# Slices of the norm scan placed among the tiles of the V projection

## The chip, the cores and the metric

The kernel runs on all 8 cores of one Trainium2 chip. Each core computes half of the rows of one of four batches (2048 of 4096), with the keys and values of the whole batch, and no core talks to another. The metric is the device time of the slowest core in microseconds.

## The reference

A transformer layer: differential attention with rotary embedding, then a feed-forward part with two gated experts, each behind a layer norm with a residual. What this case touches is the first half, q and k after rope and v, and the softmax:

```python
    q = rope((x @ Wq).reshape(b, s, 2 * H, hd)) * scaling   # in short
    k = rope((x @ Wk).reshape(b, s, 2 * NUM_KV_HEADS, hd))
    v = (x @ Wv).reshape(b, s, NUM_KV_HEADS, 2 * hd)
    scores = jnp.einsum('bhqd,bhkd->bhqk', q, k)
    probs = jax.nn.softmax(scores.astype(jnp.float32), axis=-1)
    w = probs[:, :, 0] - lam * probs[:, :, 1]
    attn = jnp.einsum('bhqk,bhkd->bhqd', w, v)
    ...                                                     # rms norm, @ Wo, residual, experts
```

Here x is the layer-normed input, D = 1024, 4096 keys, 16 heads with two halves of 32 each.

## The kernel before

Every instruction is put by hand on one of five queues (T for TensorE, V for VectorE, A for ScalarE, P for GpSimd, DMA on the queues of SP or GpSimd). A queue runs in the order in which the program text issues to it, and each instruction carries the semaphore counts that it waits for. If an instruction waits, all behind it in its queue wait too.

The stages, one after another:

- **Q pass and K pass** (p2_pass, L340): for each tile of 128 tokens a layer norm, transposes on TensorE (L277) into trb, evacuation by ScalarE into hfmb (L283), 16 projection matmuls of 512 columns (project_tile, L298) into one of two buffers pp, rope on VectorE and GpSimd (L307 to L320), transposes back and evacuation into Qfm or Kfm. The K pass also writes the transposed input to DRAM (hfm_s). On TensorE the transposes of an earlier tile stand ahead of the projection of the current one.
- **V projection** (L436 to L455): wv is loaded and cast, then for each of 32 tiles hfmb is loaded back from hfm_s, projected by 16 matmuls into pp (two buffers), and copied into Vtm, half by VectorE (L448) and half by ScalarE (L451).
- **Norm scan** (norm_scan, L476 to L496): the softmax needs no row maximum, since an upper bound of the scores serves: the root of (largest squared column norm of Q times that of K). For each of 96 slices of 512 columns (8 x 4 of Qfm, 8 x 8 of Kfm) VectorE squares the slice into sqv (L481), TensorE sums it over the partitions with a vector of ones into psN (L484), VectorE takes the maximum (L488) and merges it into gmax (L491). sqv is one buffer, so a square waits for the matmul before it; psN has two.
- **Tail** (L498 to L535): the bound and lambda are computed in some twenty tiny instructions and spread over the partitions. The first attention matmul waits for it (c_setup_done).
- **Attention** (L636 to L691): 64 groups of 32 key tiles, matmuls for scores (L636, L641), exponential on ScalarE (L671), matmuls with V and with ones. Each group's combination runs inside the next group.
- **Output projection, gate and experts.**

The lines that matter are L298, L448, L451 in the V projection and L481, L484, L488, L491 in the scan.

Of the kernel before, what the change touches and what calls it, by code (L numbers as in the profile page):

```python
# [7 lines left out]
F32 = mybir.dt.float32  # L8
BF16 = mybir.dt.bfloat16
# [5 lines left out]
QT = 2048  # L15
NT = 32
NTQ = 16
NCH = 8
# [45 lines left out]
def build_program(upto="full"):  # L64
# [46 lines left out]
    def T(fn, waits=(), inc=s_pe):  # L111
        return prog.op("tensor", fn, waits, inc)

    def V(fn, waits=(), inc=s_dve):
        return prog.op("vector", fn, waits, inc)
# [85 lines left out]
    stat = p2buf.enter_context(nc.sbuf_tensor("stat", [128, 8], F32))  # L201

    p2psum = ExitStack()
    trb = [p2psum.enter_context(nc.psum_tensor(f"trb{i}", [128, 1024], BF16)) for i in range(2)]
    trb2 = [p2psum.enter_context(nc.psum_tensor(f"trb2{i}", [128, 1024], BF16)) for i in range(2)]
    pp = [p2psum.enter_context(nc.psum_tensor(f"pp{i}", [128, 1024], F32)) for i in range(2)]

    wstage_last = [(s_dve, 0), (s_dve, 0)]

# [204 lines left out]
    p2_pass(NTQ, xq_d, c_wq, cqq_d, sqq_d, Qfm, False, {})  # L414

    if upto == "p2q":
        p2psum.close(); p2buf.close(); kvq_scope.close()
        _finalize_stub()
        return _replay_and_return()

# [4 lines left out]
    p2_pass(NT, x_d, c_wk, cosk_d, sink_d, Kfm, True, spill_cnt)  # L425

    if upto == "p2k":
        p2psum.close(); p2buf.close(); kvq_scope.close()
        _finalize_stub()
        return _replay_and_return()  # L430

    c_lastkmm = s_pe.count
    load_weight_bf16(wv_d, wbuf, eng="vector", dest_free=[(s_pe, c_lastkmm)])
    c_wv = s_dve.count
    last_vproj = [0, 0]
    for t in range(NT):  # L436
        hb = t % 2
# [15 lines left out]
               waits=[(s_pe, mm)])  # L453
        last_pp_read[ppb] = cv
        last_pp_act[ppb] = ca  # L455

    c_p2_act = s_act.count
    c_p2_dve = s_dve.count

    if upto == "p2v":  # L460
        p2psum.close(); p2buf.close(); kvq_scope.close()
        _finalize_stub()
        return _replay_and_return()

    p2psum.close()
    nrm = ExitStack()
    psN = [nrm.enter_context(nc.psum_tensor(f"psN{i}", [128, 512], F32)) for i in range(2)]
    gmax = nrm.enter_context(nc.sbuf_tensor("gmax", [1, 8], F32))
    sqv = nrm.enter_context(nc.sbuf_tensor("sqv", [128, 512], BF16))
    cg0 = V(lambda v: v.memset(gmax[:, :], 0.0))  # L470

    lastN_dve = cg0
    lastN_pe = s_pe.count
    rm_bank = [0, 0]

    def norm_scan(fm, width512, gcol):  # L476
        nonlocal lastN_dve, lastN_pe
        for c in range(NCH):
            for sl in range(width512):
                src = fm[:, (c * width512 + sl) * 512:(c * width512 + sl + 1) * 512]  # L480
                cs = V(lambda v, src=src: v.tensor_tensor(sqv[:, :], src, src, op=ALU.mult),  # L481
                       waits=[(s_pe, lastN_pe), (s_act, c_p2_act)])
                bk = sl % 2
                mm = T(lambda t, bk=bk: t.matmul(psN[bk][0:1, :], onescol[:, :], sqv[:, :],  # L484
                                                 start=True, stop=True),
                       waits=[(s_dve, cs), (s_dve, rm_bank[bk])])
                lastN_pe = mm
                rm = V(lambda v, bk=bk: v.reduce_max(gmax[:, 2:3], psN[bk][0:1, :], axis=AX.X),  # L488
                       waits=[(s_pe, mm)])
                rm_bank[bk] = rm  # L490
                lastN_dve = V(lambda v, gcol=gcol: v.tensor_tensor(  # L491
                    gmax[:, gcol:gcol + 1], gmax[:, gcol:gcol + 1], gmax[:, 2:3], op=ALU.max),
                    waits=[(s_dve, rm)])

    norm_scan(Qfm, QT // 512, 0)
    norm_scan(Kfm, S // 512, 1)  # L496

    cM1 = V(lambda v: v.tensor_tensor(gmax[:, 2:3], gmax[:, 0:1], gmax[:, 1:2], op=ALU.mult),  # L498
            waits=[(s_dve, lastN_dve)])
# [35 lines left out]
    c_setup_done = max(cS3, cM3, c_p2_dve)  # L535

    nrm.close()
    p2buf.close()

    if upto == "norms":  # L540
# [585 lines left out]
```

How the kernel before makes its waits and increments, by code:

```python
    def replay(self, eng_obj, name):  # L54
        for ws, fn, inc, incn in self.items[name]:
            for (s, v) in ws:
                eng_obj.wait_ge(s.handle, v)
            instr = fn(eng_obj)
            if inc is not None:
                assert instr is not None, f"op on {name} must return an instruction"
                instr.then_inc(inc.handle, incn)
```

## Time and profile before

| | us |
|---|---|
| median of 2 runs | 4463.84 (4463.36 to 4464.31) |
| profiled execution, time | 4462.57 |
| its span, slowest core | 4461.0 |
| spans of the 8 cores | 4420.5 to 4461.0 |

| engine, slowest core | busy us | share of the span |
|---|---|---|
| TensorE matmuls | 3181.2 | 71% |
| ScalarE | 2552.5 | 57% |
| VectorE | 1116.9 | 25% |
| GpSimd | 179.0 | 4% |

The span of a core runs from its first to its last instruction. Busy times are shares of the whole; the stages differ, so stretches are read on their own below. The granted clock of TensorE is given as a share of 2.4 GHz: 1.00 is that level and 0.50 is 1.2 GHz; a value between them is a mean over a stretch with both. A matmul's length in the record includes the way through the array, so for a run of matmuls the distance of their starts is what counts.

### The profile page before, as it was taken

To read this page: it belongs to the slowest core of one execution; us is meant where nothing else is said; L and a number is where in the kernel's file an instruction comes from. 1 tells how busy PE (TensorE), PEld (TensorE's weight loads), DVE (VectorE), ACT (ScalarE), POOL (GpSimd) and SP (SyncE) were. 2 spreads that over 40 slices of the span, in tenths; PEclk is the share of its full clock that TensorE was granted. 3 is DMA by queue.
4 is the path that set the end of the run, shared out by engine and by line. 5 is a ranking of instruction groups with operands and counts; after the bars stand their busy time and mean duration, and the time that the engine had idled before them with its cause. 6 is when DMAs were issued, how large, how long until landed. Compare 5 with 4: busy or idle time off the path is not lost.

```text
span 4461.0 us, 48592 instructions; the slowest of 8 cores (4420.5 to 4461.0 us)
## 1 busy us (share of the span) xinstructions
PE 3181.2 (71%) x16100; PEld 942.1 (21%) x16100; DVE 1116.9 (25%) x2063; ACT 2552.5 (57%) x3590; POOL 179.0 (4%) x212
## 2 busy tenths in 40 slices
PE   2526538329888888888888787878787888715598
PEld 1212213001221112221222222222222222103332
DVE  3637741550111111111111111111111111124422
ACT  1313311007877777777777878787877777703321
POOL 0213310000000000000000000000000000000000
PEclk9868869556987778887888989898888888857689
DMA  2223323000000000000000000000000000022201
GB/s 74 74 85 108 108 78 73 7 0 1 2 2 2 2 2 2 2 2 2 2 3 2 3 2 3 2 2 2 3 2 2 2 3 2 2 80 80 69 33 43
DMA packets 96042, 108.20 MB, mean 24 GB/s; under 512 B 57780, under 2 KB 70198, under 8 KB 95800
## 3 DMA queue, kind: packets, MB, share of 16 engines
q1 hardware_dynamic: 88888, 84.11, 6.5%
q0 software_dynamic: 6912, 20.98, 1.7%
q8 instruction: 137, 2.24, 0.2%
q14 instruction: 105, 0.86, 0.1%
HBM read 84.09 MB, written 20.97 MB: 24 GB/s over the span
## 4 chain that ended last, share of the span: by engine, by line
PE 44%; ACT 24%; DVE 10%; issue 10%; DMA 9%; POOL 2%; ACTq 1%; DVEq 0%; SPq 0%; POOLq 0%
ACT pt L671 22%; PE psA L649 11%; PE psS L636 10%; PE psZ L659 7%; PE pp L298 3%; PE psE L1013 3%; PE psZ L578 2%; DMA wst<-w 2%; PE psE L1018 2%; PE psZ L590 1%; DVE gmax L488 1%; DMA xqb<-xq 1%; PE psN L484 1%; POOL pb_ L312 1%; DVE stat L237 1%
## 5 line engine op out<-in xcount | busy, mean ns | idle before, releaser
L671 ACT ACTIVATE pt<-psS,mneg_bc 128x1024 bf16<-128x1024 f32 x2048 | 2197.8, 1110 | 640.2 <-PE psS L641 635.8
L649 PE MATMUL psA<-pt,Vtm 128*64 128x512 bf16 x1984 | 880.9, 444 | 458.5 <-ACT pt L671 421.2
L654 PE MATMUL psA<-pt,Vtm 128*64 128x512 bf16 x1984 | 918.5, 463 | 0.0
L663 PE MATMUL psZ<-pt,ones64b_s 128*64 128x512 bf16 x1984 | 883.1, 445 | 0.0
L659 PE MATMUL psZ<-pt,ones64b_s 128*64 128x512 bf16 x1984 | 880.5, 444 | 0.0
L641 PE MATMUL psS<-Qfm,Kfm 32*128 32x512 bf16 x2048 | 880.3, 435 | 0.0
L636 PE MATMUL psS<-Qfm,Kfm 32*128 32x512 bf16 x2048 | 878.9, 434 | 1.2 <-DVE Lmat L533 1.2
L649 PEld LDWEIGHTS psA<-pt,Vtm 128*64 128x64 bf16 x1984 | 221.5, 112 | 1077.5 <-issue 1077.5
L570 DVE RECIPROCAL zrbuf<-psZ 128x512 f32<-128x512 f32 x64 | 214.9, 3358 | 889.8 <-PE psZ L691 889.8
L636 PEld LDWEIGHTS psS<-Qfm,Kfm 32*128 32x128 bf16 x2048 | 184.2, 92 | 1093.3 <-issue 1093.3
L298 PE MATMUL pp<-wbuf,hfmb 128*128 128x512 bf16 x1280 | 347.6, 435 | 62.9 <-DMA hfmb<-hfm_s 53.6
L663 PEld LDWEIGHTS psZ<-pt,ones64b_s 128*64 128x64 bf16 x1984 | 238.4, 120 | 0.0
L659 PEld LDWEIGHTS psZ<-pt,ones64b_s 128*64 128x64 bf16 x1984 | 234.4, 118 | 0.0
L654 PEld LDWEIGHTS psA<-pt,Vtm 128*64 128x64 bf16 x1984 | 221.0, 111 | 0.0
L582 DVE COPY abuf<-psZ 64x512 f32<-64x512 f32 x64 | 43.7, 683 | 661.9 <-PE psZ L578 651.2
L298 PEld LDWEIGHTS pp<-wbuf,hfmb 128*128 128x128 bf16 x1280 | 137.6, 110 | 253.3 <-issue 154.1
L641 PEld LDWEIGHTS psS<-Qfm,Kfm 32*128 32x128 bf16 x2048 | 185.5, 93 | 0.0
L826 PE MATMUL psXO<-wo_b,atile 128*128 128x512 bf16 x256 | 84.4, 503 | 135.7 <-DMA atile<-attn_s 70.5
L277 PE MATMUL trb<-identb_s,ropeo 128*128 128x128 bf16 x384 | 38.6, 260 | 198.7 <-DVE ropeo L320 198.7
L108 POOL DMA_DIRECT2D attn_s<-anbuf x64 | 33.8, 529 | 3251.8 <-DVE anbuf L609 3251.8
L609 DVE TENSOR_TENSOR anbuf<-abuf,rstdb 64x512 bf16<-64x512 f32 x64 | 43.7, 683 | 474.0 <-ACT rstdb L604 474.0
L484 PE MATMUL psN<-sqv,onescol_s 128*1 128x512 bf16 x96 | 55.5, 578 | 146.2 <-DVE sqv L481 146.2
(139 smaller groups left out, 2287.6 us busy)
## 6 DMA issues: line engine op xcount, KB each, us to landing
xbuf<-x SPq DMA_DIRECT2D x32, 512.0 KB
xbuf<-xq SPq DMA_DIRECT2D x16, 512.0 KB
hfm_s<-hfmb POOLq DMA_DIRECT2D x32, 256.0 KB, 3.2
hfmb<-hfm_s SPq DMA_DIRECT2D x32, 256.0 KB
xqb<-xq SPq DMA_DIRECT2D x16, 512.0 KB
wst<-w SPq DMA_DIRECT2D x32, 256.0 KB
out<-ybuf POOLq DMA_DIRECT2D x16, 512.0 KB, 2.9
wstage<-wq SPq DMA_DIRECT2D x16, 256.0 KB
```

The lines of the kernel that those rows point to most:

```text
L298: last = T(lambda t, n=n, c=c: t.matmul(pp[ppb][:, n * 512:(n + 1) * 512], hfm_tile[:, c * 128:(c + 1) * 128], wmat_b[:, c * D + n * 512: ...
L484: mm = T(lambda t, bk=bk: t.matmul(psN[bk][0:1, :], onescol[:, :], sqv[:, :], start=True, stop=True), waits=[(s_dve, cs), (s_dve, rm_bank[ ...
L570: st["c1"] = V(lambda v: v.reciprocal(zrbuf[:, :], psZ[bset][:, :]), waits=[(s_satt, (m + 1) * NT)])
L578: st["c4"] = T(lambda t: t.matmul(psZ[bset][0:64, :], Lmat[:, :], tbuf[:, :], start=True, stop=True), waits=[(s_dve, st["c2"])])
L636: T(lambda t, p=p, r0=r0, g=g, j=j, qc=qc: t.matmul(psS[:, p * 1024: p * 1024 + 512], Kfm[r0:r0 + 32, g * S + j * 128: g * S + (j + 1) * 128],
L641: smm = T(lambda t, p=p, r1=r1, g=g, j=j, qc=qc: t.matmul(psS[:, p * 1024 + 512: p * 1024 + 1024], Kfm[r1:r1 + 32, g * S + j * 128: g * S ...
L649: T(lambda t, jj=jj, pm=pm, d=d, aset=aset: t.matmul(psA[aset][0:64, :], Vtm[:, jj * D + d * 64: jj * D + d * 64 + 64], pt[:, pm * 1024: p ...
L654: T(lambda t, jj=jj, pm=pm, d=d, aset=aset: t.matmul(psA[aset][64:128, :], Vtm[:, jj * D + d * 64: jj * D + d * 64 + 64], pt[:, pm * 1024 ...
L659: T(lambda t, jj=jj, pm=pm, aset=aset: t.matmul(psZ[aset][0:64, :], ones64b[:, :], pt[:, pm * 1024: pm * 1024 + 512], start=(jj == 0), sto ...
L663: prog.op("tensor", lambda t, jj=jj, pm=pm, aset=aset: t.matmul(psZ[aset][64:128, :], ones64b[:, :], pt[:, pm * 1024 + 512: pm * 1024 + 1024],
L671: A(lambda sc, p=p: sc.activation(pt[:, p * 1024: p * 1024 + 1024], psS[:, p * 1024: p * 1024 + 1024], AF.Exp, bias=mneg_bc[:, 0:1], scale ...
L1013: mm = T(lambda t_, n=n, c=c, t=t, wT=wT, e=e: t_.matmul(psE[e][:, n * 512:(n + 1) * 512], h2_all[:, t * D + c * 128: t * D + (c + 1) * 12 ...
```

## The change

The 96 slices of the scan are no longer one stage behind the V projection. They are made as a list of small functions before the V loop, and each V tile issues three of them after its two copies. 32 tiles take all 96. Each slice does the same four instructions. The two entries of sqv are the same buffer. psN and gmax are allocated ahead of the V loop; for that the transpose banks trb are freed first, and their PSUM places and those of pp swap. The tail and everything behind it are unchanged.

```diff
@@ PSUM of the projections
-    trb = [p2psum.enter_context(nc.psum_tensor(f"trb{i}", [128, 1024], BF16)) for i in range(2)]
-    trb2 = [p2psum.enter_context(nc.psum_tensor(f"trb2{i}", [128, 1024], BF16)) for i in range(2)]
+    p2trps = ExitStack()
     pp = [p2psum.enter_context(nc.psum_tensor(f"pp{i}", [128, 1024], F32)) for i in range(2)]
+    trb = [p2trps.enter_context(nc.psum_tensor(f"trb{i}", [128, 1024], BF16)) for i in range(2)]
+    trb2 = [p2trps.enter_context(nc.psum_tensor(f"trb2{i}", [128, 1024], BF16)) for i in range(2)]
...
@@ after the load of wv, ahead of the V loop
     c_wv = s_dve.count
+    c_qk_act = s_act.count
+
+    p2trps.close()
+    nrm = ExitStack()
+    psN = [nrm.enter_context(nc.psum_tensor(f"psN{i}", [128, 512], F32)) for i in range(2)]
+    gmax = nrm.enter_context(nc.sbuf_tensor("gmax", [1, 8], F32))
+    _sqv0 = nrm.enter_context(nc.sbuf_tensor("sqv0", [128, 512], BF16))
+    sqv = [_sqv0, _sqv0]
+    cg0 = V(lambda v: v.memset(gmax[:, :], 0.0))
+
+    lastN_dve = cg0
+    rm_bank = [0, 0]
+    sq_free = [s_pe.count]
+
+    def norm_slices():
+        k = [0]
+
+        def make(src, gcol):
+            def thunk():
+                nonlocal lastN_dve
+                bk = k[0] % 2
+                k[0] += 1
+                cs = V(lambda v: v.tensor_tensor(sqv[bk][:, :], src, src, op=ALU.mult),
+                       waits=[(s_pe, sq_free[0]), (s_act, c_qk_act)])
+                mm = T(lambda t: t.matmul(psN[bk][0:1, :], onescol[:, :], sqv[bk][:, :],
+                                          start=True, stop=True),
+                       waits=[(s_dve, cs), (s_dve, rm_bank[bk])])
+                sq_free[0] = mm
+                rm = V(lambda v: v.reduce_max(gmax[:, 2:3], psN[bk][0:1, :], axis=AX.X),
+                       waits=[(s_pe, mm)])
+                rm_bank[bk] = rm
+                lastN_dve = V(lambda v: v.tensor_tensor(
+                    gmax[:, gcol:gcol + 1], gmax[:, gcol:gcol + 1], gmax[:, 2:3],
+                    op=ALU.max), waits=[(s_dve, rm)])
+            return thunk
+
+        out = []
+        for fm, width512, gcol in ((Qfm, QT // 512, 0), (Kfm, S // 512, 1)):
+            for c in range(NCH):
+                for sl in range(width512):
+                    src = fm[:, (c * width512 + sl) * 512:(c * width512 + sl + 1) * 512]
+                    out.append(make(src, gcol))
+        return out
+
+    nslices = norm_slices()
     last_vproj = [0, 0]
     for t in range(NT):
...
         last_pp_read[ppb] = cv
         last_pp_act[ppb] = ca
+        for _ in range(3):
+            if nslices:
+                nslices.pop(0)()
+    while nslices:
+        nslices.pop(0)()
...
-    p2psum.close()
-    nrm = ExitStack()
...
-    norm_scan(Qfm, QT // 512, 0)
-    norm_scan(Kfm, S // 512, 1)
...
     nrm.close()
+    p2psum.close()
     p2buf.close()
```

## Rows read from the trace of the kernel before

**Rows 1.** Cores: span and mean granted TensorE clock, four of the eight.
```profile
core 1: 4461.0 us, clock 0.815
...
core 3: 4428.0 us, clock 0.831
...
core 6: 4420.5 us, clock 0.834
core 7: 4427.0 us, clock 0.830
```

**Rows 2.** Stretches, core 1: length; busy PE, PEld, DVE, ACT, POOL; clock, DMA, GB/s.
```profile
678.00:797.30 119.30, 115.00 (x512) 48.82 (x512) 22.54 (x34) 18.75 (x32) 0.00 (x0) 0.98 0.30 69
797.30:1000.00 202.70, 55.53 (x96) 7.59 (x96) 111.48 (x290) 0.40 (x2) 0.00 (x0) 0.51 0.00 0
1006.00:1040.00 34.00, 33.71 (x132) 6.36 (x132) 0.00 (x0) 24.32 (x22) 0.00 (x0) 0.50 0.00 1
```

**Rows 3.** Norm scan by lines: busy, mean ns, idle before and its releaser.
```profile
L488 DVE TENSOR_REDUCE gmax<-psN 1x1 f32<-1x512 f32 x96 | 65.1, 678 | 80.1 <-PE psN L484 80.1
```

**Rows 4.** Order of time, first V tile and last slice: start, length, engine, line.
```profile
678.32 7.96 PE L298 MATMUL pp<-wbuf,hfmb 128*128 128x512 bf16 x28 [52.76 <-DMA hfmb<-hfm_s]
...
683.80 0.69 DVE L448 CAST Vtm<-pp 128x512 bf16<-128x512 f32 x1 [8.54 <-PE pp L298]
...
998.77 0.15 DVE L491 TENSOR_TENSOR gmax<-gmax 1x1 f32<-1x1 f32 x1
...
1004.12 0.58 PE L636 MATMUL psS<-Qfm,Kfm 32*128 32x512 bf16 x1 [1.20 <-DVE Lmat L533]
```

**Rows 5.** Order of time, last V tiles and first slices.
```profile
789.04 7.07 PE L298 MATMUL pp<-wbuf,hfmb 128*128 128x512 bf16 x32 [0.45 <-DMA hfmb<-hfm_s]
...
792.76 0.69 DVE L448 CAST Vtm<-pp 128x512 bf16<-128x512 f32 x1 [3.37 <-PE pp L298]
796.22 0.69 DVE L448 CAST Vtm<-pp 128x512 bf16<-128x512 f32 x1 [2.76 <-PE pp L298]
...
796.89 0.42 DVE L481 TENSOR_TENSOR sqv<-Qfm 128x512 bf16<-128x512 bf16 x1
797.46 0.38 PE L484 MATMUL psN<-sqv,onescol_s 128*1 128x512 bf16 x1 [1.35 <-DVE sqv L481]
...
798.73 0.15 DVE L491 TENSOR_TENSOR gmax<-gmax 1x1 f32<-1x1 f32 x1
...
799.36 0.38 PE L484 MATMUL psN<-sqv,onescol_s 128*1 128x512 bf16 x1 [1.52 <-DVE sqv L481]
...
803.25 0.59 PE L484 MATMUL psN<-sqv,onescol_s 128*1 128x512 bf16 x1 [1.52 <-DVE sqv L481]
...
805.36 0.58 PE L484 MATMUL psN<-sqv,onescol_s 128*1 128x512 bf16 x1 [1.52 <-DVE sqv L481]
```

**Rows 6.** Order of time, one tile of the K projection.
```profile
504.16 1.45 ACT L283 COPY hfmb<-trb 128x128 bf16<-128x128 bf16 x8 [1.47 <-PE trb L277]
...
507.88 1.01 PE L277 MATMUL trb<-identb_s,ropeo 128*128 128x128 bf16 x8 [3.87 <-DVE ropeo L320]
...
508.69 4.89 PE L298 MATMUL pp<-wbuf,hfmb 128*128 128x512 bf16 x16
```

**Rows 7.** Stretches of 1 us of core 1, K projection and norm scan.
```profile
507.00:508.00 1.00, 0.12 (x2) 0.15 (x3) 0.99 (x2) 0.00 (x0) 0.00 (x0) 0.92 0.73 168
508.00:509.00 1.00, 1.00 (x9) 0.84 (x8) 1.00 (x2) 0.01 (x1) 0.00 (x0) 0.50 0.11 35
...
511.00:512.00 1.00, 1.00 (x6) 0.40 (x4) 0.72 (x6) 0.02 (x1) 0.00 (x0) 0.87 0.36 111
...
801.00:802.00 1.00, 0.48 (x1) 0.08 (x1) 0.27 (x2) 0.00 (x0) 0.00 (x0) 0.69 0.00 0
```

**Rows 8.** First half of attention, core 1 and then core 5.
```profile
1004.00:2400.00 1396.00, 1177.75 (x5936) 280.24 (x5936) 201.85 (x178) 1068.96 (x1028) 15.38 (x29) 0.80 0.01 2
...
1004.00:2400.00 1396.00, 1139.72 (x6101) 284.24 (x6100) 208.04 (x186) 1095.23 (x1057) 15.91 (x30) 0.86 0.01 2
```

More of the change, by code:

```diff
@@ L416, in build_program @@
     if upto == "p2q":
-        p2psum.close(); p2buf.close(); kvq_scope.close()
+        p2trps.close(); p2psum.close(); p2buf.close(); kvq_scope.close()
         _finalize_stub()
@@ L427, in build_program @@
     if upto == "p2k":
-        p2psum.close(); p2buf.close(); kvq_scope.close()
+        p2trps.close(); p2psum.close(); p2buf.close(); kvq_scope.close()
         _finalize_stub()
@@ L460, in build_program @@
     if upto == "p2v":
-        p2psum.close(); p2buf.close(); kvq_scope.close()
+        p2psum.close(); p2buf.close(); kvq_scope.close(); nrm.close()
         _finalize_stub()
         return _replay_and_return()
-    p2psum.close()
-    nrm = ExitStack()
[L467 to L493, printed above, removed]
-    norm_scan(Qfm, QT // 512, 0)
-    norm_scan(Kfm, S // 512, 1)
     cM1 = V(lambda v: v.tensor_tensor(gmax[:, 2:3], gmax[:, 0:1], gmax[:, 1:2], op=ALU.mult),
```

## The prediction

> **What bounds the kernel now.** I read the cores first, then busy time by stretches, then the order of time at three places. The slowest core spans 4461.0 us, and six of the eight lie between 4420.5 and 4428.0 [rows 1]; the time outside the span is 1.57 us (4462.57 - 4461.0) and the median of the runs shown is 1.27 us above the profiled execution. The change touches one stretch of about 320 us: the V projection, and the scan for the largest norms of Q and K behind it. In the V projection TensorE is busy for 115.00 of 119.30 us at a granted clock of 0.98; in the norm scan it is busy for 55.53 of 202.70 us at 0.51, VectorE for 111.48 [rows 2]. So neither engine is full in the scan: it is a chain, square on VectorE, matmul on TensorE, maximum on VectorE, 96 times, and VectorE waits 80.1 us for the matmuls alone [rows 3]. From the first projection matmul (678.32) to the start of the last maximum (998.77) it is 320.45 us [rows 4, 5]; this number is what the sum is made against. Attention, which follows, is two thirds of the kernel and is not edited.
>
> **The change part by part.** The 96 slices keep their four instructions. They now come in threes behind each of the 32 V tiles, so exactly 96, none left over. What matters is the order on TensorE: 16 projection matmuls of tile t, then three slice matmuls, then the 16 of tile t+1. The first slice's square stands on VectorE behind the copy of tile t, which waits for the last projection matmul of tile t. The next two squares wait for the slice before, as sqv is still one buffer (both list entries are the same tensor) and VectorE does square, maximum, merge in order. The projection of t+1 stands behind the third slice matmul. So projection and slices alternate; two of the three slice rounds and most of the third stay in the open, and only the last reduction and merge run beside the next projection.
>
> One tile at the high clock, from [rows 5]: projection start to copy start 789.04 to 792.76, 3.72 us; copy start to square start 796.22 to 796.89, 0.67 (a tiny memset lies in it, so this is an upper value by under 0.1); square to matmul 796.89 to 797.46, 0.57; two more rounds of 797.46 to 799.36, 1.90 each, 3.80; then one matmul's spacing before the projection can follow, 3.46 / 16 = 0.22, where 3.46 is copy to copy of two tiles (792.76 to 796.22). Sum 3.72 + 0.67 + 0.57 + 3.80 + 0.22 = **8.98 us per tile**. After the last slice matmul come 1.27 to the start of its merge (797.46 to 798.73), less the 0.22 counted already: 1.05. The stage is 32 x 8.98 + 1.05 = 288.4 us, 32 us less than 320.45. Of these, about 20 come because the slices would run at the high clock (1.90 against 803.25 to 805.36, 2.11 [rows 5], 96 times), the rest from the hidden maximum and from load waits that have room now.
>
> But the clock will not stay up. The K projection has almost this rhythm: a burst of 16 projection matmuls, then about 4 us without work for TensorE (3.87 us of waiting [rows 6]). There the granted clock is at 0.92 in the microsecond in which TensorE resumes, at 0.50 in the next, and 0.87 three microseconds on [rows 7]. The 16 matmuls of that tile take 4.89 us [rows 6]; at the high clock they would take 15 spacings of 0.216 and 0.38 for the last, 3.62. The extra is 1.27 us. The other row for a burst that begins low is the first V tile: projection start to copy 678.32 to 683.80, 5.48 us [rows 4], against 3.72, 1.76 more. In the new stage TensorE has 5.5 us between bursts (8.98 - 3.46) with three matmuls of 0.2 us in it. That sparse work does not hold the clock: in the scan it fell from 1.00 to 0.69 within the microsecond 801 to 802, some 5 us after the last projection, with just such matmuls running [rows 7]. I add 1.3 us per tile, near the K tile, because the clock may fall a little before or after the burst begins. The tile is 8.98 + 1.3 = 10.28, the stage 32 x 10.28 + 1.05 = **330.0 us, 9.6 more than before**. The bounds are 1.0 (fall comes while the burst is under way) and 1.76: 320.4 and 344.7 us, so 0 to +24.
>
> The Trainium skill weighs in here. On "TensorE: Matmul & The Clock Gate", section "HAM oscillation — how this bites in real kernels", it says that a loop which alternates short bursts of matmuls with waits lets the clock gate fall in every wait, so that each burst starts cold again. By that rule every tile pays as the K tiles do and the sum is 330; by the rows at the beginning of the scan alone, where slice matmuls ran at 1.00 until 801, one might take 288. The K tile's rows agree with the page.
>
> The rest costs nothing or next to it. The memset of gmax moves ahead and is one instruction. The loads of hfmb (queue of SP) wait for the projection two tiles back as before, and get longer gaps. ScalarE's copies wait for the projection alone; nothing queues behind them but the two tiny activations of the tail. PSUM banks of pp and trb swap places; each group has its own bank before and after, and nothing in the Q and K stages changes order. If TensorE loads the next projection's weights only behind the third slice, that is another 0.1 us a tile, 3 us in all, inside the range. The tail of 5.35 us from the last merge to attention (998.77 to 1004.12 [rows 4]) is the same, and attention starts at the low clock now [rows 2], after a stretch in which TensorE has next to nothing to do, which stays.
>
> **What moves beside it.** The slowest core sets the time, and it is slow because of the clock in the first half of attention: from 1004 to 2400 core 1 is granted 0.80 and has done 1028 ScalarE instructions, core 5 is granted 0.86 and has done 1057 [rows 8]. Same program, same instructions; which core is caught in low spells depends on how its work falls against the gate, and the change shifts that on every core. I take core 7 (4427.0, the middle of the eight) as the base and put a new excess of the slowest over it at 16 us, less than the 34 of before since one core stood far out, with 5 and 40 as ends. The time: 4427.0 + 9.6 + 16 + 1.57 + 1.27 = 4455.4, I say **4456 us**, against 4463.84. With both ends of both terms it is 4427.0 + 0 + 5 + 2.8 = 4435 to 4427.0 + 24 + 40 + 2.8 = 4494.
>
> **The rivals.**
> *The clock stays high.* For it: slice matmuls at 1.00 for 5 us after the last projection. Against it: the fall at 801 and the K tiles. Stage 288.4, time 4427.0 - 32 + 16 + 2.8 = 4414. Chance 0.10.
> *The clock stays low (slower than before).* If the bursts do not lift it, a tile is 6.92 (twice 3.46) + 0.26 + 0.67 + 0.57 + 2 x 2.11 + 0.43 = 13.07 and the stage 419.5: 4427.0 + 99 + 16 + 2.8 = 4545. For it: the opening of attention, where the page has TensorE busy for 33.71 of 34.00 us and yet the clock is 0.50 [rows 2]. Against it: in the K stage bursts of full-width matmuls lift it each time. This decides from about half of the tiles low throughout: (10.28 + 13.07) / 2 = 11.68, stage 374.8, time 4500. Half or more of the tiles: 0.12 together, all of them 0.05.
> *The overlap works as one would wish.* If the next projection ran on while a slice matmul waits, VectorE would set the pace: 0.67 + 3 x 1.90 = 6.37 a tile, stage 205, time 4427.0 - 115.6 + 16 + 2.8 = 4330, 3% faster. Against it: in the K tile the ropeo transposes wait 3.87 us for VectorE, and the projection queued behind them starts only after them although ScalarE had evacuated its input by about 505.6 [rows 6]. TensorE does not pass a waiting matmul. Chance 0.03.
>
> **How the numbers follow.** The forecast has 0.74, high clock 0.10, low clock in half or all tiles 0.12, full overlap 0.03, anything else 0.01. The likeliest case alone is 4435 to 4494. The range of 8 in 10 is 4420 to 4500: it takes in the near parts of the first two rivals. A difference under 2% (4375 to 4553) is about what a measurement of this kernel can't tell from no change. Faster by more needs full overlap, 0.03; slower by more needs the low clock throughout and a bad core as well, 0.04; within 2%, 0.93.
>
> **What would show it.** Right: copies of Vtm about 10.3 us apart (3.46 to 3.7 before), each triple of slices between two bursts and no projection matmul among them, the granted clock between 0.7 and 0.9 over the stage with the first part of most bursts low, stage near 330 us, attention's start about 10 us later on every core, and a smaller distance between slowest and middle core. Wrong: copies 9.0 apart at 1.00 (high clock), 13 apart at 0.50 (low clock), or 6.4 apart with slices inside the bursts (overlap). The slowest core's excess is the least certain term; if it comes out above 40 us, the forecast fails there and not in the stage.

## The result and the profile after

The changed kernel takes 4489.67 us in the median of 22 runs (4469.65 to 4508.31), the kernel before 4464.31 in the median of 21 (4447.24 to 4516.47). The ratio is 1.0051 with a 95% interval of 1.0034 to 1.0069: slower by half a per cent. The forecast was 4456 us, a touch faster; the result lies on the other side, and the interval leaves that side out.

Cores of the profiled execution after, span and mean granted clock; it answers to [rows 1]:

```profile
core 0: 4451.2 us, clock 0.838
...
core 3: 4476.8 us, clock 0.831
...
core 7: 4468.4 us, clock 0.829
```

The slowest core is no longer far out, but all have moved up: the middle of the eight is 4468 us where it was 4427 (core 7, [rows 1]).

Stretches of core 3 after, the whole new stage and then the first half of attention (length; busy PE, PEld, DVE, ACT, POOL; clock; DMA; GB/s), against [rows 2] and [rows 8]:

```profile
680.00:1030.00 350.00, 209.88 (x608) 67.88 (x608) 133.49 (x320) 18.76 (x32) 0.00 (x0) 0.78 0.10 24
1036.00:2430.00 1394.00, 1160.65 (x6000) 281.46 (x5998) 202.78 (x179) 1079.28 (x1040) 15.38 (x29) 0.83 0.01 2
```

The V projection ran at 0.98 and the scan at 0.51; the merged stage has 0.78. Its first projection matmul and its last merge, and the start of attention (order of time, start and length first), against [rows 4]:

```profile
680.41 3.91 PE L299 MATMUL pp<-wbuf,hfmb 128*128 128x512 bf16 x10 [51.82 <-DMA hfmb<-hfm_s]
```

```profile
1029.88 0.15 DVE L467 TENSOR_TENSOR gmax<-gmax 1x1 f32<-1x1 f32 x1
...
1035.24 0.58 PE L656 MATMUL psS<-Qfm,Kfm 32*128 32x512 bf16 x1 [1.20 <-DVE Lmat L552]
```

From 680.41 to 1029.88 it is 349.5 us, where the two stages had 320.45: 29.0 us longer. From the first projection matmul to the first exponential of attention the eight cores took 325.6 to 327.7 us before; after, six take 353.8 to 355.5, and cores 7 and 6 take 366.9 and 368.2. Those two have a loss of their own. A stretch of core 6 in which the high level is granted throughout reads 0.81 and not 1.00:

```profile
777.00:783.00 6.00, 3.13 (x11) 0.92 (x9) 2.18 (x5) 0.58 (x1) 0.00 (x0) 0.81 0.19 44
```

Up to about 870 us their tiles are 10.9 to 12.4 us, after that like those of the other cores. More on this third level is in the last section; the stage is read on core 3 from here on.

One tile of core 3 after, order of time; it answers to [rows 5]:

```profile
800.10 0.58 PE L460 MATMUL psN<-sqv,onescol_s 128*1 128x512 bf16 x1 [1.52 <-DVE sqv L458]
...
800.62 4.86 PE L299 MATMUL pp<-wbuf,hfmb 128*128 128x512 bf16 x16
...
805.58 0.69 DVE L494 CAST Vtm<-pp 128x512 bf16<-128x512 f32 x1 [3.86 <-PE pp L299]
806.18 0.41 DVE L458 TENSOR_TENSOR sqv<-Kfm 128x512 bf16<-128x512 bf16 x1
...
806.75 0.38 PE L460 MATMUL psN<-sqv,onescol_s 128*1 128x512 bf16 x1 [1.27 <-DVE sqv L458]
...
808.64 0.38 PE L460 MATMUL psN<-sqv,onescol_s 128*1 128x512 bf16 x1 [1.52 <-DVE sqv L458]
...
810.53 0.58 PE L460 MATMUL psN<-sqv,onescol_s 128*1 128x512 bf16 x1 [1.52 <-DVE sqv L458]
...
811.05 4.76 PE L299 MATMUL pp<-wbuf,hfmb 128*128 128x512 bf16 x16
```

This is the forecast tile, number by number. The slice matmuls begin 1.17 us behind the copy (805.58 to 806.75), 1.89 apart, and the next projection begins 0.52 behind the third (810.53 to 811.05). From projection to projection (800.62 to 811.05) it is 10.43 us. TensorE does stand behind each slice, and only the last maximum is hidden. But not all tiles are like this one. TensorE of the same core, from the next tile but one on:

```profile
821.39 4.71 PE L299 MATMUL pp<-wbuf,hfmb 128*128 128x512 bf16 x16
827.38 0.38 PE L460 MATMUL psN<-sqv,onescol_s 128*1 128x512 bf16 x1 [1.28 <-DVE sqv L458]
...
831.16 0.58 PE L460 MATMUL psN<-sqv,onescol_s 128*1 128x512 bf16 x1 [1.52 <-DVE sqv L458]
831.68 6.37 PE L299 MATMUL pp<-wbuf,hfmb 128*128 128x512 bf16 x16
839.33 0.38 PE L460 MATMUL psN<-sqv,onescol_s 128*1 128x512 bf16 x1 [1.27 <-DVE sqv L458]
841.22 0.59 PE L460 MATMUL psN<-sqv,onescol_s 128*1 128x512 bf16 x1 [1.52 <-DVE sqv L458]
...
843.84 5.42 PE L299 MATMUL pp<-wbuf,hfmb 128*128 128x512 bf16 x16
```

Projection starts are 821.39, 831.68, 843.84 and (the row after these) 854.84: tiles of 10.29, 12.16 and 11.00 us. The 16 matmuls take 4.71 us in the first, 6.37 in the second, 5.42 in the third; at the high clock they would take 3.62. The granted clock beside them, same core:

```profile
821.00:823.00 2.00, 2.00 (x5) 0.58 (x5) 0.83 (x2) 0.00 (x0) 0.00 (x0) 0.50 0.00 0
823.00:825.00 2.00, 2.00 (x9) 0.89 (x8) 0.00 (x0) 0.00 (x0) 0.00 (x0) 0.84 0.00 0
831.00:834.00 3.00, 2.84 (x7) 0.96 (x8) 0.84 (x3) 0.00 (x0) 0.00 (x0) 0.50 0.00 0
834.00:837.00 3.00, 3.00 (x8) 1.06 (x7) 0.00 (x0) 0.00 (x0) 0.00 (x0) 0.50 0.00 0
837.00:838.00 1.00, 1.00 (x4) 0.24 (x2) 0.00 (x0) 0.00 (x0) 0.00 (x0) 0.86 0.00 0
```

In the first burst the low level (0.50, 1.2 GHz) holds for its first two microseconds and is over within the next two. In the second it holds from the start at 831.68 to past 837, more than five of the 6.37 us. Then the next rounds suffer too: the slice matmul at 841.22 comes 1.89 behind the one at 839.33, but is itself at the low level, and the round behind it takes 2.10.

Who waits for whom in the stage (us in total, times, longest):

```profile
PE psN L460 <- DVE sqv L458: 130.1, 90, 1.9
```

This view ends at 1010 us and has 90 of the 96 slices; over the whole stage it is 138.7 us. So much of TensorE's idle time ends with a square of VectorE; the scan before had 146.2 us of the same kind. The wait was not hidden but moved, into the queue in front of the next projection.

### The profile page after: what moved, and what is told of

Read it like the earlier page. It is cut to its first block, busy times and chain, and to the rows that moved or that the text cites. A ratio compares the mean times of both kernels' runs of the same rounds, so it can differ in the third digit from the quotient of the medians.

```text
span 4476.8 us, 48562 instructions; the slowest of 8 cores (4451.2 to 4476.8 us)
## 1 busy us (share of the span) xinstructions
PE 3187.7 (71%) x16100; PEld 951.0 (21%) x16100; DVE 1116.6 (25%) x2063; ACT 2551.6 (57%) x3590; POOL 179.0 (4%) x212
## 4 chain that ended last, share of the span: by engine, by line
PE 45%; ACT 24%; issue 9%; DVE 9%; DMA 9%; POOL 2%; ACTq 1%; DVEq 0%; SPq 0%; POOLq 0%
ACT pt L691 23%; PE psA L669 11%; PE psS L656 10%; PE psZ L679 7%; PE pp L299 5%; PE psE L1033 3%; PE psZ L598 2%; DMA wst<-w 2%; PE psE L1038 2%; PE psZ L610 1%; DMA xqb<-xq 1%; POOL pb_ L313 1%; DMA wst<-wo 1%; PE psN L460 1%; DVE gmax L464 1%
## 5 line engine op out<-in xcount | busy, mean ns | idle before, releaser
L669 PE MATMUL psA<-pt,Vtm 128*64 128x512 bf16 x1984 | 870.1, 439 | 470.3 <-ACT pt L691 429.9
L674 PE MATMUL psA<-pt,Vtm 128*64 128x512 bf16 x1984 | 908.9, 458 | 0.0
L683 PE MATMUL psZ<-pt,ones64b_s 128*64 128x512 bf16 x1984 | 872.7, 440 | 0.0
L656 PE MATMUL psS<-Qfm,Kfm 32*128 32x512 bf16 x2048 | 869.7, 430 | 1.2 <-DVE Lmat L552 1.2
L679 PE MATMUL psZ<-pt,ones64b_s 128*64 128x512 bf16 x1984 | 870.1, 439 | 0.0
L661 PE MATMUL psS<-Qfm,Kfm 32*128 32x512 bf16 x2048 | 870.1, 430 | 0.0
L299 PE MATMUL pp<-wbuf,hfmb 128*128 128x512 bf16 x1280 | 398.2, 481 | 59.2 <-DMA hfmb<-hfm_s 51.8
L497 ACT CAST Vtm<-pp 128x512 bf16<-128x512 f32 x32 | 18.8, 586 | 375.1 <-PE pp L299 375.1
L299 PEld LDWEIGHTS pp<-wbuf,hfmb 128*128 128x128 bf16 x1280 | 148.9, 120 | 288.0 <-issue 219.2
L108 POOL DMA_DIRECT2D attn_s<-anbuf x64 | 33.8, 529 | 3264.1 <-DVE anbuf L629 3264.1
```

Source lines behind the costliest of these rows:

```text
L299: last = T(lambda t, n=n, c=c: t.matmul(pp[ppb][:, n * 512:(n + 1) * 512], hfm_tile[:, c * 128:(c + 1) * 128], wmat_b[:, c * D + n * 512: ...
L656: T(lambda t, p=p, r0=r0, g=g, j=j, qc=qc: t.matmul(psS[:, p * 1024: p * 1024 + 512], Kfm[r0:r0 + 32, g * S + j * 128: g * S + (j + 1) * 128],
L661: smm = T(lambda t, p=p, r1=r1, g=g, j=j, qc=qc: t.matmul(psS[:, p * 1024 + 512: p * 1024 + 1024], Kfm[r1:r1 + 32, g * S + j * 128: g * S ...
L669: T(lambda t, jj=jj, pm=pm, d=d, aset=aset: t.matmul(psA[aset][0:64, :], Vtm[:, jj * D + d * 64: jj * D + d * 64 + 64], pt[:, pm * 1024: p ...
L674: T(lambda t, jj=jj, pm=pm, d=d, aset=aset: t.matmul(psA[aset][64:128, :], Vtm[:, jj * D + d * 64: jj * D + d * 64 + 64], pt[:, pm * 1024 ...
L679: T(lambda t, jj=jj, pm=pm, aset=aset: t.matmul(psZ[aset][0:64, :], ones64b[:, :], pt[:, pm * 1024: pm * 1024 + 512], start=(jj == 0), sto ...
```

## The experiments

**Is it the clock?** Matmuls that nothing needs keep TensorE busy while the slices wait for VectorE.

```diff
+    psW = nrm.enter_context(nc.psum_tensor("psW", [128, 512], F32))
+    def filler(n):
+        for _ in range(n):
+            prog.op("tensor", lambda t: t.matmul(psW[:, :], identb[:, :], wbuf[:, 0:512],
+                                                 start=True, stop=True),
+                    waits=[(s_act, c_qk_act)])
...
+                filler(5 if k[0] % 3 == 1 else 6)
                 mm = T(lambda t: t.matmul(psN[bk][0:1, :], onescol[:, :], sqv[bk][:, :],
```

> The changed kernel with filler matmuls (128x512, into a spare PSUM bank, used by nothing) in front of each slice matmul, 5 before the first of a tile and 6 before the two others; they run while the slice matmul would wait for VectorE. Theory (the loss comes from the low clock at the beginning of the bursts): the granted clock over the V stage rises from 0.78 to 0.95 or more, the tiles from 10.3 to 12.0 us down to 9.0, the stage from about 350 to 289 us, and the kernel to about 4425. Rival (the tile is long for another reason, such as contention or issue on TensorE): tiles stay at 10 us or more and the kernel at 4480 or above, since more work is on TensorE.

Core 3, the stage, and the copies of two tiles (ScalarE, order of time):

```profile
690.00:960.00 270.00, 256.45 (x1078) 96.49 (x1078) 124.73 (x298) 17.58 (x30) 0.00 (x0) 1.00 0.13 29
```

```profile
822.16 0.59 ACT L505 CAST Vtm<-pp 128x512 bf16<-128x512 f32 x1 [8.41 <-PE pp L299]
831.16 0.59 ACT L505 CAST Vtm<-pp 128x512 bf16<-128x512 f32 x1 [8.41 <-PE pp L299]
```

The clock is 1.00 and nearly all tiles are 9.00 us (two of 31 are 9.35), where the forecast had worked out 8.98 for the high clock. First projection to first exponential is 297 to 298 us on all cores, 57 less than without fillers, though TensorE has 17 matmuls more in each tile, 544 in all. The kernel takes 4422.13 us, ratio to before 0.9935 (0.9877 to 0.9993). This experiment is the one that shows the cause: same order, same waits, only the clock held, and this part is not only rid of its loss but 29 us shorter than before. The rival is out.

**Is it the single sqv buffer?** Two buffers instead, the halves of ropeb, which nothing else uses by then.

```diff
-    _sqv0 = nrm.enter_context(nc.sbuf_tensor("sqv0", [128, 512], BF16))
-    sqv = [_sqv0, _sqv0]
+    sqv = [ropeb[0][:, 0:512], ropeb[0][:, 512:1024]]
...
-                       waits=[(s_pe, sq_free[0]), (s_act, c_qk_act)])
+                       waits=[(s_pe, sq_free[bk]), (s_act, c_qk_act)])
...
-                sq_free[0] = mm
+                sq_free[bk] = mm
```

> The changed kernel with two real sqv buffers, each square waiting only for the matmul two slices back. Theory (the order written for VectorE, square, maximum, merge, holds the next square back, not the buffer): no difference, matmul to matmul of two slices still 1.90 us at the high clock, stage 350. Rival (the shared buffer holds it): 1.3 to 1.5 us a round, stage 330 or less.

Two slice matmuls of one tile, core 3:

```profile
821.10 0.38 PE L459 MATMUL psN<-ropeb,onescol_s 128*1 128x512 bf16 x1 [1.28 <-DVE ropeb L457]
823.00 0.38 PE L459 MATMUL psN<-ropeb,onescol_s 128*1 128x512 bf16 x1 [1.52 <-DVE ropeb L457]
```

1.90 us apart as before, and first projection to first exponential is 353.2 to 355.9 us on the eight cores. The buffer holds nothing back; the order square, maximum, merge on VectorE does. (One run: 4472.52 us.)

**What does the low clock cost a tile, a fixed sum or one that depends on the tile's length?** Three variants change the length a little. The first puts four slices behind each of the first 24 tiles.

```diff
-        for _ in range(3):
+        for _ in range(4):
```

> The changed kernel with four slices behind each of the first 24 tiles and none behind the last 8. Theory 1 (each burst pays a fixed 1.8 us for starting low): tiles of 8.98 + 1.90 + 1.8 = 12.7 us, stage 12.7 x 24 + 28 = 333 us. Theory 2 (the tile's own length slides against the falls and rises of the clock, and a rise that comes late costs a whole further low spell): tiles settle on a common length of 13.6 us, stage about 355.

ScalarE's copies, core 3:

```profile
823.18 0.59 ACT L497 CAST Vtm<-pp 128x512 bf16<-128x512 f32 x1 [13.22 <-PE pp L299]
836.70 0.59 ACT L497 CAST Vtm<-pp 128x512 bf16<-128x512 f32 x1 [12.94 <-PE pp L299]
850.50 0.59 ACT L497 CAST Vtm<-pp 128x512 bf16<-128x512 f32 x1 [13.21 <-PE pp L299]
```

Tiles of 13.52 and 13.80 us in turn (13.6 or 13.7 was the second theory's, 12.7 the first's). A fourth round of 1.90 us made the tile almost 3 us longer. First projection to first exponential is 363.8 to 367.2. With the tail of 6 us, theory 2's stage makes 361, 3 to 6 too little, and theory 1's makes 339. The fixed sum of theory 1 falls. (One run: 4473.45 us.)

The second makes the round shorter, by issuing each merge behind the next square.

```diff
                 cs = V(lambda v: v.tensor_tensor(sqv[bk][:, :], src, src, op=ALU.mult), ...)
+                merge()
...
-                       waits=[(s_pe, mm)])
+                       waits=[(s_pe, mm), (s_dve, lastN_dve)])      # the maximum
-                lastN_dve = V(lambda v: v.tensor_tensor(
-                    gmax[:, gcol:gcol + 1], gmax[:, gcol:gcol + 1], gmax[:, 2:3],
-                    op=ALU.max), waits=[(s_dve, rm)])
+                owed.append((gcol, rm))        # merge() issues it
```

> The changed kernel with each slice's merge into gmax issued behind the next slice's square. Same work, but the round is shorter by the merge and its wait, 1.90 - 0.22 = 1.68 us, so the tile at the high clock is 8.98 - 0.44 = 8.54. Theory 1 (a tile pays a fixed extra for the clock): each tile 0.44 shorter, 14 us over the stage, first V matmul to first exponential 355 - 14 = 341 us. Theory 2 (the tile's length slides against the falls and rises of the clock): the tiles settle at 10.24 us without the excursions to 11.2 and 12.0, 328 us for the stage and 334 us to the first exponential, so 21 us less. Kernel about 4465 against 4485 of the changed one and 4464 of before.

Copies of core 0:

```profile
827.69 0.59 ACT L505 CAST Vtm<-pp 128x512 bf16<-128x512 f32 x1 [9.65 <-PE pp L299]
837.93 0.58 ACT L505 CAST Vtm<-pp 128x512 bf16<-128x512 f32 x1 [9.65 <-PE pp L299]
848.17 0.59 ACT L505 CAST Vtm<-pp 128x512 bf16<-128x512 f32 x1 [9.65 <-PE pp L299]
```

The tiles are 10.24 us. On all cores they lie between 10.15 and 10.42 us, but for the first tile of two cores (11.0 and 11.1), and there is no excursion to 12. First projection to first exponential is 334.9 to 337.8 us: 19 less than the changed kernel, although the chain became only 12 us shorter (rounds of 1.71 instead of 1.90 us, two in each tile). That is near theory 2's 334; theory 1 had 341. The kernel takes 4448.03 us, ratio 1.0001 (0.9979 to 1.0023): of the loss nothing is left that this measurement can see, though this part is still 9 us longer than before. The third adds one tiny instruction of VectorE to each round.

```diff
                     op=ALU.max), waits=[(s_dve, rm)])
+                V(lambda v: v.tensor_tensor(stat[0:1, 1:2], stat[0:1, 0:1], stat[0:1, 0:1],
+                                            op=ALU.max))
```

> The changed kernel with one more tiny VectorE instruction (about 0.1 us) behind each merge, so a round is 2.00 us and a tile at the high clock 9.18. Theory 1 (fixed extra): 0.2 us a tile, 6 us in all, first V matmul to first exponential 361 us. Theory 2 (sliding): the excursions come more often, every third tile near 12.2 and none below 10.6, mean 11.4, 369 us, 14 more.

Copies of core 3:

```profile
823.59 0.59 ACT L499 CAST Vtm<-pp 128x512 bf16<-128x512 f32 x1 [10.70 <-PE pp L299]
834.26 0.59 ACT L499 CAST Vtm<-pp 128x512 bf16<-128x512 f32 x1 [10.08 <-PE pp L299]
846.55 0.59 ACT L499 CAST Vtm<-pp 128x512 bf16<-128x512 f32 x1 [11.71 <-PE pp L299]
857.79 0.59 ACT L499 CAST Vtm<-pp 128x512 bf16<-128x512 f32 x1 [10.64 <-PE pp L299]
```

Here are 10.67, 12.29 and 11.24 us in turn, and over the stage a tile of 12.0 us or more comes every third or fourth time, where in the changed kernel it comes about every sixth. First projection to first exponential is 363.3 to 365.5 us, 9 to 10 more than the changed kernel. That lies between the two numbers (361 and 369): the sliding shows in the tiles, but its size was set too high, as some tiles of 10.4 us remain. The tiny instruction made the round 1.97 us long, not 2.00. The one run took 4509.16 us; two of its cores had the third level in the last 110 us, so this time is no measure of the edit.

**Is the scan before at a loss through the clock, too?** The kernel before, with six fillers ahead of each slice matmul of its scan.

```diff
                 bk = sl % 2
+                for _ in range(6):
+                    prog.op("tensor", lambda t: t.matmul(psW[:, :], identb[:, :],
+                                                         wbuf[:, 0:512],
+                                                         start=True, stop=True),
+                            waits=[(s_act, c_p2_act)])
```

> The kernel before, with 6 filler matmuls in front of each slice matmul of its norm scan and nothing moved. Theory (0.21 us of every round of the scan are the low clock): matmul to matmul 1.90 us from beginning to end against 2.10, the scan 183 us against 203, V stage unchanged, first V matmul to first exponential 307 us. Rival (the short matmul alone does not get faster in the chain): 2.1 us, no gain, or a loss where fillers stand in the way.

Cores 0 to 3 take 307.9 to 309.3 us from first projection to first exponential, 18 less, as worked out. Cores 4 to 7 take 327.5 to 328.2, as before. The scan's second half on core 3, then on core 6, and last the V projection of core 4, in which no filler stands:

```profile
900.00:980.00 80.00, 75.06 (x298) 24.64 (x295) 49.12 (x129) 0.00 (x0) 0.00 (x0) 1.00 0.00 1
```

```profile
900.00:1000.00 100.00, 98.10 (x353) 30.93 (x353) 58.33 (x151) 0.00 (x0) 0.00 (x0) 0.87 0.00 1
```

```profile
700.00:800.00 100.00, 99.26 (x374) 41.19 (x381) 16.20 (x24) 13.78 (x24) 0.00 (x0) 0.81 0.28 63
```

The fillers gained on every core. From the first maximum of the scan to the last it is 200.0 to 200.3 us on the cores before; here it is 180.7 on cores 0 to 3, 182.7 on cores 4 and 5 and 191.2 on 6 and 7. What took the gain back is a third level of the clock, 0.81. On cores 4 and 5 it lay over the whole V projection, ahead of the first filler: copies come 4.20 us apart there, and from first to last copy it is 130 us where it was 113. Cores 6 and 7 had it in part of the V projection (120 us) and in most of the scan, where a round takes 2.03 us. On cores 4 and 5 this level began without any filler; on 6 and 7 it came back as the scan began, and whether the fillers called it there is open. See the last section. The one run took 4445.42 us, the kernel before on this chip 4446.68.

**Is the order on TensorE what keeps the overlap away?** The three slice matmuls move into the next tile's projection, between its matmuls. Squares are issued a tile ahead, into three buffers, and the maxima before the tile's copy.

```diff
+        for c in range(NCH):
+            for n in range(2):
...
+            if c in (1, 3, 5):
+                slice_matmul((c - 1) // 2)
+        maxima(t)
+        if t + 1 < NT:
+            squares(t + 1)
         cv = V(lambda v, t=t, ppb=ppb: v.tensor_copy(
...
-        for _ in range(3):
-            if nslices:
-                nslices.pop(0)()
```

> Both kernels' work in another order: the three slice matmuls stand inside the 16 projection matmuls of the next tile (three sqv buffers, three psN banks), their squares are issued a tile ahead, and the maxima and merges before that tile's copy. Nothing is left out. Theory (TensorE waits behind a slice matmul, and that order is all that keeps the overlap away): a tile takes what VectorE needs, 3 x (0.41 + 0.68 + 0.25) + 0.69 = 4.7 us, the clock stays at 1.00, stage 152 us, kernel about 4464 - 174 = 4290, ratio 0.961. Rival (slices and projection disturb each other even so, by the clock or by PSUM): tiles of 6 us or more, stage 200 or more, kernel above 4335.

Core 0, from one tile's copy to the next:

```profile
743.66 0.59 ACT L511 CAST Vtm<-pp 128x512 bf16<-128x512 f32 x1 [4.11 <-PE pp L496]
744.36 0.38 PE L464 MATMUL psN<-ropeb,onescol_s 128*1 128x512 bf16 x1
...
744.67 1.04 PE L496 MATMUL pp<-wbuf,hfmb 128*128 128x512 bf16 x4
...
748.35 0.59 ACT L511 CAST Vtm<-pp 128x512 bf16<-128x512 f32 x1 [4.11 <-PE pp L496]
```

The tile is 4.69 us (743.66 to 748.35), the slice matmul at 744.36 is followed by projection matmuls 0.31 later, and first projection to first exponential is 158.4 to 159.2 us on cores 2, 3, 6 and 7 instead of 354. On cores 0, 1, 4 and 5 it is 164.6 to 167.4, since from about 790 us on their tiles are 5.58 us, at the level of 0.81. The kernel takes 4271.31 us, ratio to before 0.9602 (0.9545 to 0.9658). This is what the change could have been: the same instructions, with three buffers and banks instead of two, and the slices ahead of their need.

**Can more be had?** Two further versions.

```diff
-        cv = V(lambda v, t=t, ppb=ppb: v.tensor_copy(
-            Vtm[:, t * D + 512:(t + 1) * D], pp[ppb][:, 512:1024]),
-               waits=[(s_pe, mm)])
+        A(lambda sc, t=t, ppb=ppb: sc.copy(Vtm[:, t * D + 512:(t + 1) * D],
+                                           pp[ppb][:, 512:1024]),
+          waits=[(s_pe, mm)])
...
+        if t == 0:
+            lambda_block()                    # moved here from the tail
...
+    filler(14)
     bM = T(lambda t: t.matmul(psN[0][:, 0:1], onesrow[:, :], gmax[:, 5:6], start=True, stop=True),
...
+    filler(5)
```

> The kernel with the slice matmuls inside the projection, and three things more: ScalarE copies both halves of a V tile, lambda is computed behind the first V tile instead of in the tail, and fillers on TensorE keep it busy through the tail (14 before the matmul that spreads the bound, 5 behind it). Nothing is left out. A tile is then TensorE's 19 matmuls of 0.216, 4.1 us, against 4.69, so 18 us less in the stage; 3 us less in the tail; and if attention starts at the high clock and holds it, its first group takes 45 instead of 50.8 us. In all 22 to 28 us under the kernel without these, about 4245. Rival on the last point: the first group has too little work on TensorE without a combination in it to stay at the high clock, still 50.8 us, and the kernel at 4251.

The first 39 us of attention here, core 1, and 40 us of it in the version ahead of this one:

```profile
840.00:879.00 39.00, 29.96 (x194) 8.36 (x192) 0.12 (x1) 33.92 (x32) 0.00 (x0) 1.00 0.00 1
```

```profile
844.00:884.00 40.00, 38.98 (x154) 7.41 (x154) 0.00 (x0) 28.74 (x27) 0.00 (x0) 0.50 0.00 1
```

Held at the high clock through the tail, attention's first group takes 39.1 us on all cores of this run instead of 50.8; the rival is wrong here. But the tile stayed at 4.69 us: TensorE, not VectorE, set it already (ScalarE's copies start 4.69 us apart in both versions), so my 4.1 was wrong, and 18 of the expected 22 to 28 us are missing. The 3 us of the tail are missing too: first projection to first exponential is 160.7 to 162.1 us, not less than the 158.4 to 159.2 above. Lambda's matmul now stands in TensorE's queue inside the second tile and waits 2.49 us there (core 3), and that tile is 7.6 us or longer: the fault of the change itself, once more. The kernel takes 4271.02 us, ratio 0.9596 (0.9551 to 0.9640), no different from the simpler version. The middle core has 4249.8 us against 4259.2 there, on another chip; the slowest gives it back.

```diff
-            if c in (1, 3, 5):
-                slice_matmul((c - 1) // 2)
+            if c == 3:
+                for k in range(3):
+                    slice_matmul(k)
```

> The kernel with ScalarE copies, early lambda and fillers in the tail, but the three slice matmuls stand in a row in the middle of the 16 projection matmuls and no longer apart. In the trace of that kernel a slice matmul between projection matmuls costs TensorE 0.41 us (743.02 to 743.33 behind it and 0.97 instead of 0.86 for the four ahead of it), twice its 0.216, and the tile is 16 x 0.216 + 3 x 0.41 = 4.69 us. Theory (the price is the change of weights between a 128-column and a 1-column load, paid per change): tile 16 x 0.216 + 3 x 0.216 + 0.2 = 4.3 us, stage 12 us shorter, kernel about 4258. Rival (the price is each slice matmul's own, its weights load with nothing to hide behind): 4.69 us and no gain.

Core 3, copies of two tiles, and the stage of core 3 and of core 1:

```profile
743.78 0.59 ACT L549 CAST Vtm<-pp 128x512 bf16<-128x512 f32 x1 [3.22 <-PE pp L536]
...
748.08 0.59 ACT L549 CAST Vtm<-pp 128x512 bf16<-128x512 f32 x1 [3.22 <-PE pp L536]
```

```profile
700.00:820.00 120.00, 120.00 (x532) 46.06 (x531) 95.01 (x253) 30.06 (x56) 0.00 (x0) 1.00 0.26 60
```

```profile
700.00:820.00 120.00, 120.00 (x445) 42.04 (x443) 78.73 (x208) 24.72 (x47) 0.00 (x0) 0.82 0.23 53
```

On cores 2 to 7 the tile is 4.30 us, as the theory had it: the price is per change of the weights. But core 1 runs the stage at 0.82, and so does core 0; their tiles are 5.19 us, and first projection to first exponential is 175 to 177 us where the other six have 148 to 149.5. Core 1 ends last here, 23 us behind the next, but in two of the other three executions it is core 5. The kernel takes 4292.49 us where 4258 was expected, ratio 0.9607 (0.9572 to 0.9641): no gain over the two before it. And the fillers in the tail, the same as before, did not do their work a second time. Attention on core 3:

```profile
832.00:870.00 38.00, 38.00 (x152) 7.15 (x150) 0.00 (x0) 27.52 (x26) 0.00 (x0) 0.50 0.00 1
```

Only on cores 2 and 5 did its first group take 39.1 us. On cores 3, 4, 6 and 7 it began at 1.00, fell to 0.50 within about 4 us and took 49.7 to 49.8; on cores 0 and 1 it took 50.0.

**The changed kernel once more, unedited, on the chip of the last run.**

> The changed kernel once more, unedited, beside the kernel before on the same chip, so that the time of the variants can be set against it. Theory (tiles between 10.3 and 12.0 us, mean 10.9, stage 350, about 29 more than before): middle core 4455 to 4461, time 4475 to 4490, ratio 1.005 to 1.010. Rival (the first measurement was one chip's): ratio 1.000 to 1.003, tiles settled at 10.3 us.

4475.32 us, ratio 1.0037 (1.0013 to 1.0061), the middle core 4454.8. The ratio falls between the two expectations and the time on the edge of the first, but the tiles decide: all eight cores again have 10.3, 12.0, 11.2, 10.6, 10.4, 10.3 us one after another, and 353.5 to 355.6 us from first projection to first exponential. The loss in the stage is no property of one chip.

## Why the prediction was wrong

The forecast went by 4427.0 (middle core) + 9.6 (stage) + 16 (excess of the slowest core) + 2.8. Over 23 executions of the changed kernel the middle core (the median of the eight) has 4460.8 us in the median and the slowest lies 28.3 above it. So two terms were too small.

- **The tile at the high clock, 8.98 us: right.** With fillers it is 9.00. Each of its parts is in the trace: 1.17 us from copy to slice matmul (1.24 forecast with the memset in it), rounds of 1.89. One part was short: from the third slice matmul to the projection I allowed 0.22 us, and at the low clock, where this mostly falls, it is 0.52. This 0.3 is part of the extra below.
- **The order on TensorE, and what is hidden: right.** The two rounds and a half stand in the open, and moving the slices inside the projection took 190 us out.
- **The clock falls in each gap: right.** This was the part the page of the Trainium skill bore on ("TensorE: Matmul & The Clock Gate", section "HAM oscillation — how this bites in real kernels"), and its rule that each burst starts cold agrees with the trace: on cores 0, 3 and 6 every burst that stands behind a slice begins at 0.50.
- **The extra for the clock, "I add 1.3 us per tile, near the K tile": the step that failed.** The stage is 349.5 us, so a tile is (349.5 - 1.05) / 32 = 10.89 us and the extra 1.91. That is 0.6 us a tile or 19.5 us over the term I took, and over the upper bound of 1.76 as well (344.7 us). I took the extra as a property of the burst and read it from two bursts. The row of the K tile was a good one, and in the new stage the good tiles have 10.29 to 10.43. But the extra is no constant. Tiles that can settle take 10.24 us, as with the merge behind the square; this tile is a little longer, and each one comes out nearer to that length, 10.6, 10.4, 10.3, until in one burst the clock does not come back after 2 to 3 us but only after more than 5. The 16 matmuls then take 6.37 us instead of 4.7 and the tile 12.0, the next 11.2, and it begins again. Six tiles have 64.9 us, mean 10.8. What in the clock's own rhythm decides that one burst is missed, no run here takes apart. That the extra grows with the tile's length is shown: with 8.60 us of work at the high clock it is 1.64, with 8.98 it is 1.91, with 9.12 about 2.05 and with 10.88 it is 2.77. In single tiles it jumps (from 10.3 to 12.0, then back over 11.2, 10.6 and 10.4); on the mean of a stage a smooth growth fits these four points as well.
- **The bound was no bound.** The first V tile begins at the low clock and I took its 1.76 us as the most that a burst can lose. The worst burst here loses 6.37 - 3.62 = 2.75, and the rounds of slices at the low level 0.2 each besides. That the low level can hold for most of a burst is what my rival "the clock stays low" priced; I took it for all tiles or every second, and it is one or two in six. The prediction worked from the two levels alone; the third, 0.81, cost cores 6 and 7 of the profiled execution 13 us more.
- **The excess of the slowest core, 16 us: too small.** It is 28.3 us in the first measurement and 21.5 in the second. For the kernel before it was 34 in the one execution that I read, and the medians on three chips are 12.5, 17.1 and 30.9. So it differs between chips and executions as much as between the kernels, and nothing here shows that the change made it larger or smaller. What the trace has beside it is a lower clock in early attention: core 3, slowest after, is granted 0.83 from 1036 to 2430 and has done 1040 instructions of ScalarE there, while core 0, fastest, has 0.85 and 1053. No run changes that clock alone. In 16 of 23 executions of the first measurement core 1 was the slowest, but not on the other chips. Why it is that core is open; no run here separates the core, its data and the moment at which its attention begins.
- **The signs.** 24 of the 34 us between 4456 and 4489.7 are the middle core's (4460.8 against 4436.6), 12 the excess; medians of parts do not add up to the median of the whole, which leaves -3. The middle core moved by 33.8 us in this measurement, 5 more than the stage explains; against the 13 executions of the kernel before on the chip of the repeat it moved by 27.9 (4426.9 to 4454.8), no more than the stage. With the measured stage term, 29.0, the same sum gives 4474.8, slower than before: the sign hung on this one term and on an excess which I had let shrink by 18 us. A gain that rests on the slowest core becoming luckier is not one to build on. My range's upper end of 4500 held the time, yet its centre had the wrong side.
- **Small slips that nothing hangs on.** The row at 998.77 is the last merge, which the prediction once calls the last maximum; both stages are measured to the merge. The stage at the low clock is 32 x 13.07 + 1.05 = 419.3 us, not 419.5. Copies before were 3.45 to 4.6 us apart, not 3.46 to 3.7.

## What to carry to other kernels

Work placed among other work is hidden only if no engine has to stand behind its wait: put the waiting instruction after enough ready ones in its queue, here inside the next projection with its inputs made a tile ahead (4 per cent), not between two bursts (a loss). Where an engine's bursts and gaps are a few microseconds long, read the granted clock of several neighbouring periods, not of one, and test the sum against a period a little longer and a little shorter: 0.07 us more in each round cost 10 us here, and 0.19 less gave back 19. If a gap can't be closed, filler matmuls that hold the clock are cheap to try. Read the clock and the stage on all eight cores before a gain or a loss is put down to an edit.

## What was new of the hardware

- **The clock's cost grows with the period.** Tiles with 8.60, 8.98, 9.12 and 10.88 us of work at the high clock took 10.24, 10.89, about 11.2 and 13.65 us on average. Lengthening the wait costs more than its own length.
- **A third level, for two neighbouring cores at a time.** In some stretches cores were granted 0.81 in place of 1.00: matmuls of 512 columns then start 0.26 us apart instead of 0.22. In the stages read here it came to cores 6 and 7 of the changed kernel, whose TensorE was idle for nearly 40% of the stage, to 4 and 5 and then 6 and 7 of the run with fillers in the scan (for 161 us on end, beginning in the V projection), to 0 and 1 and 4 and 5 of the run with the slices inside the projection, and to 0 and 1 of the run with the slices in a row. It is in no core of the profiled executions of the kernel before and of the repeat. What calls it up is open. The Trainium skill describes such a level in "TensorE: Matmul & The Clock Gate", section "Seeing it yourself": once three cores of a die run dense matmuls a current limit takes the die to 13/16 of the clock. The 0.81 and the 0.26 against 0.216 us agree with that ratio (16/13 is 1.23); that it takes pairs of cores and leaves the other two of the die at 1.00 does not.
- **A change of stationary width costs.** A matmul with a one-column weight between matmuls with 128-column weights cost TensorE 0.41 us each when alone, and three in a row 0.84 in all (tile 4.30 less 3.46). No run separates the width from the change of weights as such.
- **Attention's opening at 0.50 does not lift itself out.** Begun there, its first group takes 50.8 us, with TensorE busy for nearly all of it, on all cores of the kernel before, of the changed kernel and of three variants. Begun at the high clock it can hold it (39.1 us on all cores of one run, on two of another), but on four cores of that other run it fell back at once.
